# Perceiver layer on eight cores: head products by output tile, value rests spread between the scalings, row sums of wo on ScalarE

## The chip, the cores and the metric

One Trainium2 chip, eight cores. All run the same program at the same time, four on each of the two batch rows, every one for its own 33 query tokens. The metric is the device time of the slowest core in microseconds (us), as the median of several executions. TensorE is called PE in the profile, VectorE DVE, ScalarE ACT, GpSimd POOL, and the queue that issues the loads SP.

## The reference, cut to what matters

```python
x = x + xattn(layernorm(x), ctx, ctx)      # 16 heads of 32, Wq, Wk, Wv, Wo with biases; ctx has 2048 rows
x = x + attn(layernorm(x), W_Q, W_K, W_V)  # for each token: softmax over a head's channels, K^T V, then Q
x = x + ffn(layernorm(x), W_r, W_k, W_v, mu_r, mu_k)   # mix with the token before, sigmoid gate, squared relu

# xattn, end:
out = einsum('bhqk,bhkd->bhqd', softmax(q k^T / sqrt(32)), ctx @ Wv + bv)
return out @ Wo + bo
```

x is (2, 128, 512), ctx (2, 2048, 512), all in float32.

## The kernel before, in words

The width of 512 is four tiles of 128 channels (KT = 4). The 16 heads come in two halves of 8 (HALVES), a half is two output tiles (MPH = 2) of four heads (HPT), and one half's head-and-token columns are HC = 264. Wk is absorbed into the queries, so the logits are context times absorbed queries, and Wv is applied after the weighting: `weighted` sums context rows weighted by the probabilities into u, one PSUM bank for each of the four input tiles; u is scaled by the reciprocal of the sums; `head_output` multiplies by Wv; biases are added; `output_half` multiplies by Wo.

Large products are made of parts: a high part in fp32r or bf16 and rests, each made by ScalarE (a rounding copy, `weight_part`, line 783) and VectorE (a subtraction, `weight_rest` 948, `value_rest` 952, `value_last` 957, `weight_last` 964). GpSimd makes the rests of w_k (1377) and wo's mean columns. This preparation of weights for later stages is put by hand between the steps of the attention. The order on each engine is the order in which its block issues; waits are on semaphores, written by hand.

What the change touches, by time:

- About 91 to 96 us. VectorE subtracts wo's high part for the first half (1158), sums the rows of wo's second half (1159) and goes on with p_lo (1034) and w_q's last parts (964). ScalarE makes p_hi (770), the last two of which wait for TensorE to free a slot. GpSimd waits for the row sums (`wo_sum`), then makes `wo_mean` and `wo_less`; ScalarE adds `wo_less` to wo's second half later (857).
- About 107 to 112 us. VectorE adds the first half's output into the residual (1175, 1176), makes more weight parts, then waits for the feature means of TensorE (336), centres the residual (1181, 1182) and makes two value rests (952).
- About 111 to 116 us. `weighted_last` (533 to 535) finishes the second half bank by bank, six matmuls for a bank, each followed by a count on `pv_last`. VectorE scales every bank as it is done (`u_sb`, 1188), the last in two halves, with one value rest after the first bank and one after the second. Behind the third bank's matmuls TensorE does the head product of input tile 0, for both output tiles (519); after the fourth bank those of input tiles 1 to 3, input tile by input tile.
- About 116 to 119 us. When an output tile is complete (`o_mm`), VectorE adds the bias for two of its heads (1195) and ScalarE for the other two (867), after ScalarE's casts of the value rests. `output_half(1)` (561) multiplies by wo in two banks: outputs 0 and 1, then 2 and 3, each over both input tiles. When a bank is complete (`y_mm`), VectorE makes that half of the centred residual and its parts (1202, 941, 942; count on `cen_split`), for which the key projection (370) waits.
- About 132 to 134 us. While VectorE prepares `xmix` (1295) for the f_k product (346), TensorE runs four matmuls (332) whose result nobody reads.

Of the kernel before, what the change touches and what calls it, by code (L numbers as in the profile page):

```python
# [18 lines left out]
ALU = mybir.AluOpType  # L19
ACT = mybir.ActivationFunctionType  # L20
AX_X = mybir.AxisListType.X

CORES = 8
P = 128
# [3 lines left out]
KT = D // P  # L28
# [6 lines left out]
HPT = P // HD  # L35
CPB = CORES // B
TQ = -(-(LQ + CPB - 1) // CPB)
GC = HPT * TQ
HALVES = 2
MPH = KT // HALVES  # L40
HC = MPH * GC
PAIRS = NKT // 2
SLOTS = 6
TRC = HC // 3
TP = 96
# [8 lines left out]
BIASED = HPT // 2  # L54
# [18 lines left out]
def perceiver(nc, x, consts, wq, wkt, ctx_t, ctx_r, wv, wo, w_q, w_k, w_v, f_k, f_r, f_v, out):  # L73
    with ExitStack() as ctx:
# [6 lines left out]
        def place(name, shape, dt=F32):  # L81
            n = 2 if dt is BF16 else 4
            for k in shape[1:]:
                n *= k
            t = nc.alloc_sbuf_tensor_at(name, shape, dt, offset=at[0])
            at[0] += (n + 31) // 32 * 32
            return t
# [32 lines left out]
        ones_r = place("ones_r", [P, P], F32R)  # L120
# [31 lines left out]
        w_sb = {n: place(n + "_sb", [P, KT, D]) for n in TAIL_WEIGHTS}  # L152
# [52 lines left out]
        a_t = place("a_t", [P, MPH, TP])  # L205
# [4 lines left out]
        wo_sum = place("wo_sum", [P, MPH])  # L210
# [21 lines left out]
        ps = ctx.enter_context(nc.psum_tensor("ps", [P, 8, 512], F32))  # L232
# [89 lines left out]
        def _(pe):  # L322
# [5 lines left out]
            def stay_busy(n, bank):  # L328

                w = w_parts["w_q"]  # L330
                for _ in range(n):
                    pe.matmul(ps[:, bank, :], w[:, 0, 0, 0:P], w[:, 0, 0, :], start=True, stop=True)
# [172 lines left out]
                for kt in range(KT):  # L505
                    head_output(h, kt)

            def head_output(h, kt):
                if kt == 0:
                    pe.wait_ge(in_w["wv"], 16)  # L510
                if h == 0 and kt % 2 == 0:
                    pe.wait_ge(S["u_act"], kt // 2 + 1)
                banks = ((4, 6), (4, 5))[h]
                for i in range(MPH):
                    if h:

                        pe.wait_ge(S["u_dve"], kt + 1 + (i if kt == KT - 1 else 0))
                    m = h * MPH + i
                    last = pe.matmul(ps[:, banks[i], 0:GC], w_sb["wv"][:, kt, m * P:m * P + P], u_sb[:, h, kt, i * GC:(i + 1) * GC],  # L519
                                     start=kt == 0, stop=kt == KT - 1)  # L520
                    if kt == KT - 1 and (h or i == MPH - 1):
                        last.then_inc(S["o_mm"], 1)

            def weighted_last():

                g = HALVES * PAIRS - 1
                pe.wait_ge(S["p_hi_set"], g + 1)
                pe.wait_ge(S["p_lo_set"], g + 1)
                for dt in range(KT):
                    o, d = ps[:, dt, 0:HC], slice(dt * P, dt * P + P)  # L530
                    for i, t in enumerate((NKT - 2, NKT - 1)):
                        hi, lo = p_hi[:, g % SLOTS, i, :], p_lo[:, HALVES - 1, t, :]
                        pe.matmul(o, cr_hi[:, t, d], hi, start=False, stop=False)
                        pe.matmul(o, cr_hi[:, t, d], lo, start=False, stop=False)
                        last = pe.matmul(o, cr_lo[:, t, d], hi, start=False, stop=i == 1)
                    last.then_inc(S["pv_last"], 1)
                    if dt == KT - 2:
                        head_output(1, 0)
                for kt in range(1, KT):
                    head_output(1, kt)  # L540

            def output_half(h):

                if h == 0:
                    pe.wait_ge(S["a_split"], 2)
                    pe.wait_ge(S["wo_last"], 1)
                    for m in range(KT):
                        for part in range(PARTS):
                            o = ps[:, 6, (m * PARTS + part) * TQ:(m + 1) * PARTS * TQ]
                            for i in range(MPH):  # L550
                                last = pe.matmul(o, wo_parts[:, part, i, m * P:m * P + P], upper(a_parts[:, 0:PARTS - part, i, :]),
                                                 start=part == 0 and i == 0, stop=part == PARTS - 1 and i == MPH - 1)
                    last.then_inc(S["y_mm"], 1)
                    return
                pe.wait_ge(S["wo_centred"], MPH)
                for bank, outs in ((7, range(KT // 2)), (2, range(KT // 2, KT))):
                    for i in range(MPH):
                        pe.wait_ge(S["a_set"], HPT + (i + 1) * BIASED)
                        pe.wait_ge(S["a_act"], (i + 1) * (HPT - BIASED))
                        for m in outs:  # L560
                            last = pe.matmul(ps[:, bank, m * TP:(m + 1) * TP], w_sb["wo"][:, MPH + i, m * P:m * P + P], a_t[:, i, :],  # L561
                                             start=i == 0 and m == outs[0], stop=i == MPH - 1 and m == outs[-1])
                    last.then_inc(S["y_mm"], 1)

            def output_mean():

# [71 lines left out]
            for h in range(2):  # L638
                pe.wait_ge(S["cen_split"], h + 1)
                last = project_keys(range(h * KT // 2, (h + 1) * KT // 2))  # L640
# [7 lines left out]
                      start=True, stop=True).then_inc(S["spread_mm"], 1)  # L648
# [8 lines left out]
                      start=True, stop=True).then_inc(S["ksum_mm"], 1)  # L657
# [4 lines left out]
            for part in range(PARTS):  # L662
                pe.matmul(ps[:, 5, :], same[:, :], under[:, part, :, :, :].rearrange("p t j m -> p (t j m)"),
                          start=part == 0, stop=False)
            for part in range(PARTS):
                pe.matmul(ps[:, 6, 0:H], same[:, :], under_last[:, part, :, :].rearrange("p j m -> p (j m)"),
                          start=part == 0, stop=False)
# [8 lines left out]
            for g in range(NG + 1):  # L676
                n = P if g < NG else H
                last = pe.transpose(ps[0:n, 1, g * HD:(g + 1) * HD], v_flat[:, g * P:g * P + n], const[0:HD, C_ID, 0:HD])
# [5 lines left out]
            for g in range(NG):  # L684
                if G_BANKS[g] == 0:
                    pe.wait_ge(S["mean1_set"], 1)
                pe.matmul(ps[:, G_BANKS[g], 0:GW], k_flat[:, g * P:(g + 1) * P], q_flat[:, g * GW:(g + 1) * GW],
                          start=True, stop=True).then_inc(S["g_mm"], 1)
            pe.matmul(ps[0:H, 4, 0:H], k_flat[:, NG * P:NG * P + H], q_flat[:, NG * GW:NG * GW + H],
                      start=True, stop=True).then_inc(S["g_mm"], 1)  # L690

            pe.wait_ge(S["v_copied"], 2)
            for g in range(NG):
                pe.wait_ge(S["g_set"], g + 1)
                last = pe.matmul(ps[:, 5, g * P:(g + 1) * P], v_rows[:, g, :, :].rearrange("p j e -> p (j e)"), g_m[:, g, :],
                                 start=False, stop=g == NG - 1)
# [3 lines left out]
                      start=False, stop=True).then_inc(S["h_mm"], 1)  # L700
# [2 lines left out]
            pe.matmul(ps[:, 0, 0:TQ], avg[:, :], share[:, :], start=True, stop=True).then_inc(S["h_mean"], 1)  # L703


            stay_busy(4, 7)
            pe.wait_ge(in_w["f_k"], 16)
            pe.wait_ge(S["pad_set"], 1)
            pe.wait_ge(S["mix_k"], 1)
# [14 lines left out]
        def _(act):  # L724
# [40 lines left out]
            def high_parts(h, pair):  # L765
                g = h * PAIRS + pair
                act.wait_ge(S["p_set"], g + 1)
                if g >= SLOTS:
                    act.wait_ge(S["pv_mm"], g - SLOTS + 1)
                act.activation(p_hi[:, g % SLOTS, :, :], sc[:, h, 2 * pair:2 * pair + 2, :], ACT.Copy).then_inc(S["p_hi_set"], 1)  # L770
# [66 lines left out]
                act.activation(u_sb[:, 0, o, :], ps[:, 4 + o.start:4 + o.stop, 0:HC], ACT.Copy).then_inc(S["u_act"], 1)  # L837
            weight_part("w_q", 1, 1)
            sum_high(1)
            for pair in range(SLOTS, PAIRS):  # L840
                high_parts(1, pair)
            act.wait_ge(S["wo_rest"], 1)
            act.activation(wo_parts[:, 1, :, :], w_sb["wo"][:, 0:MPH, :], ACT.Copy).then_inc(S["wo_second"], 1)
            act.wait_ge(S["sum_mm"], 1)
# [77 lines left out]
        def _(dve):  # L922
# [27 lines left out]
            def value_rest(kt):  # L950
                dve.wait_ge(part_set["f_v"], kt * 2 // KT + 1)
                dve.tensor_tensor(w_sb["f_v"][:, kt, :], w_sb["f_v"][:, kt, :], w_parts["f_v"][:, 0, kt, :],
                                  ALU.subtract).then_inc(rest_set["f_v"], 1)
# [6 lines left out]
            def weight_last(name, half):  # L960

                o = slice(half * KT // 2, (half + 1) * KT // 2)
                dve.wait_ge(part_set[name], half + 3)
                dve.tensor_tensor(w_parts[name][:, 2, o, :], w_sb[name][:, o, :], w_parts[name][:, 1, o, :], ALU.subtract).then_inc(last_set[name], 1)
# [191 lines left out]
            dve.wait_ge(S["wo_first"], 1)  # L1156
            wo_half = w_sb["wo"][:, 0:MPH, :]
            dve.tensor_tensor(wo_half, wo_half, wo_parts[:, 0, :, :], ALU.subtract).then_inc(S["wo_rest"], 1)
            dve.tensor_reduce(wo_sum[:, :], w_sb["wo"][:, MPH:KT, :], AX_X, ALU.add).then_inc(S["wo_sum"], 1)
            low_parts(1, SLOTS + 1)  # L1160
            for half in range(2):
                weight_last("w_q", half)
            dve.wait_ge(S["sum_mm"], 2)
            link(dve.reciprocal(rs[:, :], ps[:, 7, 0:HC]))
            own_heads()
# [19 lines left out]
            for dt in range(KT):  # L1185
                dve.wait_ge(S["pv_last"], dt + 1)
                for c in ((slice(0, HC),) if dt < KT - 1 else (slice(0, GC), slice(GC, HC))):
                    dve.tensor_tensor(u_sb[:, 1, dt, c], ps[:, dt, c], rs[:, c], ALU.mult).then_inc(S["u_dve"], 1)
                if dt < 2:
                    value_rest(2 + dt)  # L1190
            for i in range(MPH):
                dve.wait_ge(S["o_mm"], 2 + i)
                for j in range(BIASED):
# [162 lines left out]
        def _(pool):  # L1356
# [25 lines left out]
            pool.memset(k_t[:, :, :, :], 0.0).then_inc(S["rows_zero"], 1)  # L1382
            pool.memset(q_t[:, :, :], 0.0).then_inc(S["rows_zero"], 1)

            pool.wait_ge(S["wo_sum"], 1)
            pool.tensor_tensor(wo_mean[:, :, :], over(wo_sum[:, :], P), tiles_over(avg[:, :], MPH),
                               ALU.mult).then_inc(S["wo_mean"], 1)
            pool.tensor_scalar(wo_less[:, :], wo_sum[:, :], -1.0 / D, None, ALU.mult).then_inc(S["wo_less"], 1)
# [87 lines left out]
```

## Time and profile before

| | us |
|---|---|
| median of 3 runs | 145.65 |
| lowest and highest | 145.39, 145.96 |
| the profiled execution | 146.0 |
| its span on the slowest core (core 4) | 144.2 |
| spans of the eight cores | 142.7 to 144.2 |
| TensorE busy | 138.9 |
| VectorE busy | 117.9 |
| ScalarE busy | 89.4 |
| GpSimd busy | 19.5 |

The span goes from the first to the last instruction of a core; what lies between it and the execution's time is launch and end. Times within the profile are from the span's start. Matmul records overlap, since one starts while the one before drains through the array: the distance from start to start is what a matmul costs in a row, and its duration is that plus the way through the array. VectorE's and ScalarE's records overlap a little too. An fp32 matmul is two instructions in the profile.

### The profile page before, as it was taken

The page shows a single profiled execution, that of the slowest core. Times are in us where ns is not written, and L with a number is a line of the kernel's source. Part 1 is how long each engine was busy: PE and PEld are TensorE (multiplying, and loading weights), DVE is VectorE, ACT ScalarE, POOL GpSimd, SP SyncE. Part 2 cuts the span into 40 slices and gives each one's busy share as a digit, 9 for nine tenths or more (in the row PEclk, how much of TensorE's full clock was granted, in tenths as well). Part 3 has the DMA queues.
Part 4 walks back from the last instruction along what each step waited for, and adds up shares of the span by engine and source line. Part 5 has one row for each costly group of instructions (what it writes and reads, how often), then busy time and mean ns, then how long its engine had stood idle before and what let it go on. Part 6 is the DMA issues. An engine that isn't in the chain of part 4 may idle for free.

```text
span 144.2 us, 3119 instructions; the slowest of 8 cores (142.7 to 144.2 us)
## 1 busy us (share of the span) xinstructions
PE 138.9 (96%) x1269; PEld 135.7 (94%) x1270; DVE 117.9 (82%) x216; ACT 89.4 (62%) x155; POOL 19.5 (14%) x38
## 2 busy tenths in 40 slices
PE   7998999999999999999999999999999989999991
PEld 7997999999999999999999999999999979986991
DVE  0439293989689999888999999899999969779874
ACT  4146544967498487851499787355568487985700
POOL 4400000000000000030000002069960100220000
PEclk9999999999999999999999999999999999999998
DMA  4899999999400000007999900062253300000001
GB/s 75 214 297 315 295 338 321 338 323 323 159 2 5 0 0 0 5 0 223 234 323 282 382 16 5 0 195 95 80 216 127 166 0 5 0 5 0 0 5 36
DMA packets 4621, 19.47 MB, mean 135 GB/s; under 512 B 512, under 2 KB 1024, under 8 KB 2816
## 3 DMA queue, kind: packets, MB, share of 16 engines
q1 hardware_dynamic: 4608, 19.28, 41.9%
q8 instruction: 10, 0.16, 0.5%
q14 instruction: 3, 0.02, 0.1%
HBM read 19.15 MB, written 0.13 MB: 134 GB/s over the span
## 4 chain that ended last, share of the span: by engine, by line
PE 85%; DMA 5%; DVE 4%; SPq 1%; issue 1%; ACT 0%; ACTq 0%
PE ps L483 10%; PE ps L489 10%; PE ps L418 10%; PE ps L422 10%; PE ps L426 10%; PE ps L484 10%; DMA ct_raw<-in_ctx_t 5%; PE ps L346 5%; PE ps L358 3%; PE ps L519 3%; PE ps L561 1%; PE ps L370 1%; PE ps L394 1%; PE ps L576 1%; DVE ct_lo L995 1%
## 5 line engine op out<-in xcount | busy, mean ns | idle before, releaser
L483 PE MATMUL ps<-p_hi,cr_hi 128*128 128x264 f32 x120 | 30.8, 287 | 0.0
L484 PE MATMUL ps<-p_hi,cr_lo 128*128 128x264 f32 x120 | 30.4, 284 | 0.0
L484 PEld LDWEIGHTS ps<-p_hi,cr_lo 128*128 128x128 f32 x120 | 22.6, 189 | 0.0
L483 PEld LDWEIGHTS ps<-p_hi,cr_hi 128*128 128x128 f32 x120 | 22.6, 188 | 0.0
L757 ACT ACTIVATE sc<-ps 128x264 f32<-128x264 f32 x32 | 12.4, 389 | 12.5 <-PE ps L426 10.4
L418 PE MATMUL ps<-qp_hi,ct_hi 128*128 128x264 f32 x120 | 19.8, 286 | 0.0
L489 PE MATMUL ps<-p_lo,cr_hi 128*128 128x264 f32 x120 | 19.5, 285 | 0.0
L422 PE MATMUL ps<-qp_hi,ct_lo 128*128 128x264 f32 x120 | 19.5, 284 | 0.0
L426 PE MATMUL ps<-qp_lo,ct_hi 128*128 128x264 f32 x120 | 19.5, 284 | 0.0
L489 PEld LDWEIGHTS ps<-p_lo,cr_hi 128*128 128x128 f32 x120 | 16.6, 188 | 0.0
L422 PEld LDWEIGHTS ps<-qp_hi,ct_lo 128*128 128x128 f32 x120 | 16.6, 188 | 0.0
L418 PEld LDWEIGHTS ps<-qp_hi,ct_hi 128*128 128x128 f32 x120 | 16.5, 188 | 0.0
L426 PEld LDWEIGHTS ps<-qp_lo,ct_hi 128*128 128x128 f32 x120 | 16.5, 188 | 0.0
L770 ACT ACTIVATE p_hi<-sc 128x528 fp32r<-128x528 f32 x16 | 10.3, 641 | 7.6 <-PE ps L489 7.5
L995 DVE TENSOR_TENSOR ct_lo<-ct_raw,ct_hi 128x1024 fp32r<-128x1024 f32 (+1 forms) x10 | 9.9, 1010 | 3.1 <-ACT ct_hi L742 2.9
L1034 DVE TENSOR_TENSOR p_lo<-sc,p_hi 128x528 fp32r<-128x528 f32 x16 | 11.3, 706 | 0.9 <-ACT p_hi L770 0.4
L763 ACT ACTIVATE sc<-sc 128x528 f32<-128x528 f32 x16 | 9.9, 634 | 1.2 <-DVE sc L1030 1.2
L1011 DVE TENSOR_TENSOR top<-top,sc 128x528 f32<-128x528 f32 x12 | 8.5, 705 | 2.4 <-ACT sc L757 2.4
L1001 DVE TENSOR_TENSOR cr_lo<-cr_raw,cr_hi 128x1024 fp32r<-128x1024 f32 x8 | 9.8, 1223 | 0.8 <-ACT cr_hi L746 0.6
L1030 DVE TENSOR_TENSOR sc<-sc,shift 128x1056 f32<-128x1056 f32 x8 | 10.0, 1254 | 0.1
L742 ACT ACTIVATE ct_hi<-ct_raw 128x1024 fp32r<-128x1024 f32 (+1 forms) x9 | 8.3, 918 | 1.7 <-DMA ct_raw<-in_ctx_t 1.6
L1043 DVE TENSOR_TENSOR acc<-acc,sc 128x528 f32<-128x528 f32 x12 | 8.4, 703 | 0.1
(232 smaller groups left out, 255.8 us busy)
## 6 DMA issues: line engine op xcount, KB each, us to landing
cr_raw<-in_ctx_r SPq DMA_DIRECT2D x4, 1024.0 KB, 23.2
ct_raw<-in_ctx_t SPq DMA_DIRECT2D x2, 1024.0 KB, 15.5
wq_sb<-in_wq SPq DMA_DIRECT2D x4, 256.0 KB, 6.8
wkt_sb<-in_wkt SPq DMA_DIRECT2D x4, 256.0 KB, 8.3
ct_raw<-in_ctx_t SPq DMA_DIRECT2D x4, 256.0 KB, 8.0
ct_raw<-in_ctx_t SPq DMA_DIRECT2D x2, 512.0 KB, 10.7
w_q_sb<-in_w_q SPq DMA_DIRECT2D x1, 1024.0 KB, 6.8
w_k_sb<-in_w_k SPq DMA_DIRECT2D x1, 1024.0 KB, 10.6
```

Of the source, the lines that this page charges most:

```text
L418: pe.matmul(o, ct_hi[:, t, kt, :], qp_hi[:, kt, c], start=kt == 0, stop=False)
L422: pe.matmul(o, ct_lo[:, t, kt, :], qp_hi[:, kt, c], start=False, stop=False)
L426: last = pe.matmul(o, ct_hi[:, t, kt, :], qp_lo[:, kt, c], start=False, stop=kt == KT - 1)
L483: pe.matmul(o, cr_hi[:, t, d], hi, start=t == 0, stop=False)
L484: pe.matmul(o, cr_lo[:, t, d], hi, start=False, stop=False)
L489: last = pe.matmul(o, cr_hi[:, t, d], lo, start=False, stop=t == NKT - 1)
L757: act.activation(sc[:, h, t, :], ps[:, n % 2, 0:HC], ACT.Copy).then_inc(S["s_set"], 1)
L763: act.activation(src, src, ACT.Exp, scale=SCALE).then_inc(S["p_set"], 1)
L770: act.activation(p_hi[:, g % SLOTS, :, :], sc[:, h, 2 * pair:2 * pair + 2, :], ACT.Copy).then_inc(S["p_hi_set"], 1)
L995: dve.tensor_tensor(ct_lo[:, o, :, :], ct_raw[:, o, :, :], ct_hi[:, o, :, :].bitcast(F32), ALU.subtract).then_inc(S["ct_lo_set"], 1)
L1030: dve.tensor_tensor(o, o, tiles_over(shift[:, h, :], 4), ALU.add).then_inc(S["sub_set"], 1)
L1034: dve.tensor_tensor(p_lo[:, h, 2 * pair:2 * pair + 2, :], sc[:, h, 2 * pair:2 * pair + 2, :], p_hi[:, (h * PAIRS + pair) % SLOTS, :, :].bi ...
```

## The change

Five edits:

1. The head products after the last bank run output tile by output tile: input tiles 1, 2, 3 for output tile 0, then for output tile 1.
2. The projection waits for output tile 0's biases, does outputs 0, 1 and 2 of that input tile, then waits for tile 1; outputs 0 and 1 are complete after five matmuls, 2 and 3 after eight.
3. The value rests 2 and 3 stand after the second and third bank's scaling, not after the first and second.
4. The row sums of wo's second half are made by two ScalarE copies in place with an accumulated output, between its last two p_hi; VectorE's reduction goes, and one of its w_q parts moves ahead of p_lo.
5. Of the four unread matmuls of 512 columns two stay, and three in fp32r of 66, 96 and 128 columns follow.

```diff
-            def head_output(h, kt):
+            def head_output(h, kt, tiles=range(MPH)):
...
-                for i in range(MPH):
+                for i in tiles:
...
-                for kt in range(1, KT):
-                    head_output(1, kt)
+                for i in range(MPH):
+                    for kt in range(1, KT):
+                        head_output(1, kt, (i,))
...
-                for bank, outs in ((7, range(KT // 2)), (2, range(KT // 2, KT))):
-                    for i in range(MPH):
-                        pe.wait_ge(S["a_set"], HPT + (i + 1) * BIASED)
-                        pe.wait_ge(S["a_act"], (i + 1) * (HPT - BIASED))
-                        for m in outs:
-                            last = pe.matmul(ps[:, bank, m * TP:(m + 1) * TP], w_sb["wo"][:, MPH + i, m * P:m * P + P], a_t[:, i, :],
-                                             start=i == 0 and m == outs[0], stop=i == MPH - 1 and m == outs[-1])
-                    last.then_inc(S["y_mm"], 1)
+                pe.wait_ge(S["a_set"], HPT + BIASED)
+                pe.wait_ge(S["a_act"], HPT - BIASED)
+
+                def output(i, m):
+                    return pe.matmul(ps[:, 7 if m < KT // 2 else 2, m * TP:(m + 1) * TP], w_sb["wo"][:, MPH + i, m * P:m * P + P],
+                                     a_t[:, i, :], start=i == 0 and m % 2 == 0, stop=i == MPH - 1 and m % 2 == 1)
+
+                for m in range(KT // 2 + 1):
+                    output(0, m)
+                pe.wait_ge(S["a_set"], HPT + MPH * BIASED)
+                pe.wait_ge(S["a_act"], MPH * (HPT - BIASED))
+                output(1, 0)
+                output(1, 1).then_inc(S["y_mm"], 1)
+                output(1, 2)
+                output(0, 3)
+                output(1, 3).then_inc(S["y_mm"], 1)
...
-            stay_busy(4, 7)
+            stay_busy(2, 7)
+            for n in (2 * TQ, TP, P):
+                pe.matmul(ps[:, 7, 0:n], ones_r[:, :], ones_r[:, 0:n], start=True, stop=True)
...
-            for pair in range(SLOTS, PAIRS):
-                high_parts(1, pair)
+            high_parts(1, SLOTS)
+            for i in range(MPH):
+                row = w_sb["wo"][:, MPH + i, :]
+                act.activation(row, row, ACT.Copy, accum_out=wo_sum[:, i:i + 1]).then_inc(S["wo_sum"], 1)
+            high_parts(1, SLOTS + 1)
...
-            dve.tensor_reduce(wo_sum[:, :], w_sb["wo"][:, MPH:KT, :], AX_X, ALU.add).then_inc(S["wo_sum"], 1)
+            weight_last("w_q", 0)
             low_parts(1, SLOTS + 1)
-            for half in range(2):
-                weight_last("w_q", half)
+            weight_last("w_q", 1)
...
-                if dt < 2:
-                    value_rest(2 + dt)
+                if 0 < dt < KT - 1:
+                    value_rest(1 + dt)
...
-            pool.wait_ge(S["wo_sum"], 1)
+            pool.wait_ge(S["wo_sum"], MPH)
```

On VectorE, around the scaling of the second half's banks (u_sb), before:

```order
L1182 TENSOR_TENSOR res_cen<-res,std 128x132
L952 TENSOR_TENSOR f_v_sb<-f_v_sb,f_v_parts 128x512 x2
L1188 TENSOR_TENSOR u_sb<-ps,rs 128x264
L952 TENSOR_TENSOR f_v_sb<-f_v_sb,f_v_parts 128x512
L1188 TENSOR_TENSOR u_sb<-ps,rs 128x264
L952 TENSOR_TENSOR f_v_sb<-f_v_sb,f_v_parts 128x512
L1188 TENSOR_TENSOR u_sb<-ps,rs 128x264
L1188 TENSOR_TENSOR u_sb<-ps,rs 128x132 x2
L1195 TENSOR_TENSOR a_t<-ps,x_cols 32x33 x4
```

and now:

```order
L1195 TENSOR_TENSOR res_cen<-res,std 128x132
L966 TENSOR_TENSOR f_v_sb<-f_v_sb,f_v_parts 128x512 x2
L1201 TENSOR_TENSOR u_sb<-ps,rs 128x264 x2
L966 TENSOR_TENSOR f_v_sb<-f_v_sb,f_v_parts 128x512
L1201 TENSOR_TENSOR u_sb<-ps,rs 128x264
L966 TENSOR_TENSOR f_v_sb<-f_v_sb,f_v_parts 128x512
L1201 TENSOR_TENSOR u_sb<-ps,rs 128x132 x2
L1208 TENSOR_TENSOR a_t<-ps,x_cols 32x33 x4
```

The third and fourth value rest (f_v_sb) have each moved behind one more scaling. On TensorE, from the head products after the last bank to the first matmul of the key projection, with the semaphores that each waits for, before:

```order
L519 MATMUL ps<-u_sb,wv_sb 128x132 [waits u_dve] x6
L561 MATMUL ps<-a_t,wo_sb 128x96 [waits a_act,a_set,wo_centred]
L561 MATMUL ps<-a_t,wo_sb 128x96
L561 MATMUL ps<-a_t,wo_sb 128x96 [waits a_act,a_set]
L561 MATMUL ps<-a_t,wo_sb 128x96
L561 MATMUL ps<-a_t,wo_sb 128x96 [waits a_act,a_set]
L561 MATMUL ps<-a_t,wo_sb 128x96
L561 MATMUL ps<-a_t,wo_sb 128x96 [waits a_act,a_set]
L561 MATMUL ps<-a_t,wo_sb 128x96
L370 MATMUL ps<-cen_parts,w_k_parts 128x99 [waits cen_split,lasts_w_k,parts_w_k]
```

and now:

```order
L519 MATMUL ps<-u_sb,wv_sb 128x132 [waits u_dve] x6
L561 MATMUL ps<-a_t,wo_sb 128x96 [waits a_act,a_set,wo_centred]
L561 MATMUL ps<-a_t,wo_sb 128x96 x2
L561 MATMUL ps<-a_t,wo_sb 128x96 [waits a_act,a_set]
L561 MATMUL ps<-a_t,wo_sb 128x96 x4
L370 MATMUL ps<-cen_parts,w_k_parts 128x99 [waits cen_split,lasts_w_k,parts_w_k]
```

Three matmuls stand ahead of the wait for input tile 1 instead of two, and nothing waits behind it. The six head products have the same rows in both, as only their tiles have changed places.

## Rows read from the trace of the kernel before

**Rows 1.** The page, busy time, share of the span and instructions of an engine.

```profile
PE 138.9 (96%) x1269; PEld 135.7 (94%) x1270; DVE 117.9 (82%) x216; ACT 89.4 (62%) x155; POOL 19.5 (14%) x38
```

**Rows 2.** The chain of waits, 94 to 120 us: start us, us, what.

```profile
95.12 1.80 PE ps L519 x16
...
113.50 0.69 PE ps L519 x4
...
114.92 1.33 PE ps L519 x10
...
116.33 0.28 ACT a_t L867
...
116.93 0.14 issue
117.07 2.16 PE ps L561 x16
...
119.27 0.75 PE ps L370 x15
```

**Rows 3.** Timeline of VectorE: start us, us, line, operation, [idle before <- releaser].

```profile
93.01 1.22 DVE L1159 TENSOR_REDUCE wo_sum<-wo_sb 128x2 f32<-128x1024 f32 x1
...
105.76 2.19 DVE L964 TENSOR_TENSOR f_r_parts<-f_r_sb,f_r_parts 128x1024 bf16<-128x1024 f32 x1
...
109.93 1.22 DVE L964 TENSOR_TENSOR f_r_parts<-f_r_sb,f_r_parts 128x1024 bf16<-128x1024 f32 x1
111.07 0.29 DVE L1181 TENSOR_REDUCE std<-ps 128x33 f32<-128x132 f32 x1
...
111.72 1.29 DVE L952 TENSOR_TENSOR f_v_sb<-f_v_sb,f_v_parts 128x512 f32<-128x512 f32 x2
112.93 0.42 DVE L1188 TENSOR_TENSOR u_sb<-ps,rs 128x264 f32<-128x264 f32 x1
113.28 0.68 DVE L952 TENSOR_TENSOR f_v_sb<-f_v_sb,f_v_parts 128x512 f32<-128x512 f32 x1
...
114.22 0.68 DVE L952 TENSOR_TENSOR f_v_sb<-f_v_sb,f_v_parts 128x512 f32<-128x512 f32 x1
114.82 0.83 DVE L1188 TENSOR_TENSOR u_sb<-ps,rs 128x264 f32<-128x264 f32 x3
...
118.38 0.23 DVE L1202 TENSOR_TENSOR cen_parts<-res_cen,ps 128x66 f32<-128x66 f32 x1 [0.55 <-PE ps L561]
...
118.90 0.23 DVE L942 TENSOR_TENSOR cen_parts<-cen_parts 128x66 f32<-128x66 f32 x1
```

**Rows 4.** Timeline of ScalarE.

```profile
93.27 0.65 ACT L770 ACTIVATE p_hi<-sc 128x528 fp32r<-128x528 f32 x1 [2.05 <-PE ps L489]
...
107.86 1.32 ACT L857 ACTIVATE wo_sb<-wo_sb,wo_less 128x512 f32<-128x512 f32 x2
...
114.93 1.06 ACT L783 ACTIVATE f_v_parts<-f_v_sb 128x1024 bf16<-128x1024 f32 x1 [0.82 <-DVE f_v_sb L952]
```

**Rows 5.** Timeline of TensorE, feature means and the last matmuls of the third and fourth bank.

```profile
109.42 0.39 PE L336 MATMUL ps<-res,avg 128*128 128x132 f32 x2
...
113.17 0.28 PE L535 MATMUL ps<-p_hi,cr_lo 128*128 128x264 f32 x1
...
114.64 0.28 PE L535 MATMUL ps<-p_hi,cr_lo 128*128 128x264 f32 x1
```

**Rows 6.** Timeline of GpSimd, rests of w_k.

```profile
97.61 3.43 POOL L1377 TENSOR_TENSOR w_k_sb<-w_k_sb,w_k_parts 128x512 f32<-128x512 f32 x3 [1.13 <-DVE w_q_parts L964]
...
104.72 2.14 POOL L1377 TENSOR_TENSOR w_k_sb<-w_k_sb,w_k_parts 128x512 f32<-128x512 f32 x1
```

**Rows 7.** Timelines of TensorE and VectorE, unread matmuls and the f_k operand.

```profile
132.42 1.03 PE L332 MATMUL ps<-w_q_parts 128*128 128x512 bf16 x4
133.10 0.30 DVE L1295 TENSOR_TENSOR xmix<-cen_parts,mix 128x132 f32<-128x132 f32 x1
133.54 0.66 PE L346 MATMUL ps<-xmix,f_k_sb 128*128 128x96 f32 x4
```

## The prediction

> **What bounds the kernel now.** I read the page's busy shares first: TensorE is busy for 96% of the span and VectorE for 82% [rows 1]. So nearly every microsecond is TensorE's, and a change that removes no matmul can only gain where TensorE stands still or waits for its operands. The chain of waits, read next over the end of the second attention half, shows where that is [rows 2]. The head product of input tile 0 (line 519) starts at 113.50, the others run to 116.25, where the tenth of the last twelve ends, then ScalarE's bias additions (line 867) start at 116.33, and the projection (line 561) starts only at 117.07. Its sixteen instructions take 2.16 us, and the key projection (line 370) starts at 119.27. Each fp32 matmul is two instructions here; where nothing waits, they follow each other at 0.11 us (1.80 over 16).
>
> The timelines of the other engines say who is late. TensorE is ready for the first head product one step after the matmul at 113.17, at 113.29 [rows 5], but VectorE scales u tile 0 only at 112.93 to 113.35, although the bank it needs was complete at 111.99 (banks take six matmuls, 0.73 us: the third ends at 113.45, so the second at 112.72 and the first at 111.99). VectorE was occupied with two value rests until then [rows 3]. At the other end, ScalarE's cast of the f_v rests runs from 114.93 to 115.99, and waited for VectorE's last value rest, 114.22 to 114.90 [rows 3, 4]. After that stage every core runs 25.0 us (core 4: 144.2 less 119.27), so what counts is when the key projection starts.
>
> **Row sums of wo on ScalarE.** VectorE loses one reduction of 1.22 us, 93.01 to 94.23 [rows 3]. ScalarE gets two activations of 128x512. The nearest row is its own pair of that size with a bias, 1.32 us [rows 4]; without the bias it should be no more, with the accumulator perhaps 0.2 more. They go ahead of a cast that waited 2.05 us for TensorE until 93.27 [rows 4], so 1.3 to 1.5 us is hidden; were the cover gone, the cast, the second wo part and the copies of the sums would each come as much later, and VectorE's reciprocals wait for the last. Before anything on GpSimd waits for the sums, they are done some 1.5 us earlier than now.
>
> On VectorE the 1.2 us should travel down the queue, which is nearly without idle time. It is taken in where VectorE must wait for TensorE: the feature means end at 109.81 [rows 5], and what hangs on them now takes 0.65 us up to 111.72 and 1.29 us for the two value rests [rows 3]. So these could end at 109.85 + 0.65 + 1.29 = 111.79, 1.2 us earlier than now, and in time for the u tile at 112.03. What can eat the saving: at 105.76 a VectorE subtraction took 2.19 us instead of the 1.22 of the same operation at 109.93, while GpSimd's subtraction of 104.72 took 2.14 instead of a third of 3.43 [rows 3, 6]. One stood while the other ran. Two such blocked instructions on VectorE in the new order, should they come, would take 2 x 0.97 us and with it the whole saving; the saving may be anything from 0 (GpSimd's work lands elsewhere on VectorE) to 1.2 us; I take 1.0, because GpSimd's work hangs on VectorE's and moves with it.
>
> That is what the Trainium skill states (SBUF — State Buffer, "Who interferes with whom"): a VectorE instruction with two SBUF inputs and a GpSimd instruction that reads SBUF lock each other out for a whole instruction. By that rule the trace agrees; alone it would have the gain hang on which instruction starts first, which is the first rival below.
>
> A saving of 0.5 us is enough for what follows: u1 can't start before its bank's end at 112.72, and right behind today's u0 it would start at 113.28 at the latest.
>
> **Value rests spread between the scalings.** VectorE now does u0, u1, rest, u2, rest, u3 in two halves. From its rows (u 0.35 from start to start, 112.93 to 113.28, a rest 0.60, 114.22 to 114.82) and TensorE's bank ends (111.99, 112.72, 113.45) I get: u0 112.03, u1 112.76, rest 113.10, u2 113.70, rest 114.04 to 114.72, u3 from 114.68. TensorE's first head product then no longer waits: 0.21 us of gap and 0.08 us of a slow second instruction go, and the last bank ends at 114.63 instead of 114.92 [rows 2, 5]. So u3's halves come at 114.68 and 114.88, ending at 114.96 and 115.16, instead of 115.44 and 115.64 [rows 3]. ScalarE's cast can start at 114.75 instead of 114.93: only 0.18 earlier, since the last value rest has a later place in the queue.
>
> **Head products tile by tile.** After the last bank (next start 114.47) TensorE does input tiles 1, 2 of output tile 0 (four instructions, to 114.92), waits some 0.1 us for u3, pays 0.1 us of restart, and ends output tile 0 at 115.50, against 116.24 [rows 2]. Output tile 1 ends at 116.17. VectorE's half of the bias additions can start at 115.54 and is done early. ScalarE's half waits for the cast, 114.75 + 1.06 = 115.81; it starts there instead of at 116.33, and its first two (0.59 us up to the issue at 116.93 [rows 2]) are done at 116.39. With the same 0.14 us of issue [rows 2] the projection starts at **116.53, 0.54 us earlier**.
>
> **Projection in the new order.** Sixteen instructions without a wait would take 15 x 0.11 + 0.05 of restart + 0.28 for the last, 2.0 us; they take 2.16, so the wait for input tile 1 before the fifth costs 0.16. After the change six instructions stand ahead of that wait, 0.72 us, so it is reached at 117.25; ScalarE's second tile is done at 117.00. No wait is left. The first half of the outputs is complete with the tenth instruction, not the eighth, 0.22 us later in the row: 0.54 + 0.16 - 0.22 = 0.48, so at 117.86 instead of 118.34. The second half ends at 118.53 instead of 119.23. The key projection waits for VectorE's three steps after the first half, which now take 0.75 us, 118.38 to 119.13 [rows 3]; they end at 118.65, and with the 0.14 us of issue it starts at **118.79 instead of 119.27: 0.48 us**. The second half's three steps end at 119.41, before TensorE needs them (0.98 us after its start). All later waits hang on this start, so I carry 0.48 us to the end.
>
> **Filler matmuls.** Four of 512 columns become two, and three of 66, 96 and 128 columns in fp32r. Before, the four run from 132.42 at 0.215 us each, and have left the array by 133.30; the f_k matmul starts at 133.54, because its operand is finished at 133.40 [rows 7]. So the filler holds nothing up now. No row has so narrow an fp32r matmul: from below three at 0.11 us (the weight load's pace), ending at 133.20; from above the 264-column pace of 0.12 us four times over for 290 columns, 0.54 us, ending at 133.39. Both end before the operand; I take 0, range 0 to 0.1 us of loss.
>
> **Sum.** Saved 0.48 us, filler 0. The profiled execution took 146.0 us for its span of 144.2, and lies 0.35 us over the median of 145.65; I subtract from the median: **145.17 us**, 0.33% less. Differences within 0.5% (0.73 us) a measurement of this kernel can hardly tell from none.
>
> **Rivals.**
> - *The saving on VectorE is eaten* (0.15). For it: the two blocked instructions of rows 3 and 6. Against: VectorE's queue and GpSimd's shift together. The place is VectorE's queue ahead of 111.72. If nothing arrives, u0 stays at 112.93 and u1 follows at 113.28, u3's rest to 114.56, the cast to 115.28 to 116.34, the additions start at 116.33 as now, and the fifth matmul ahead of the first result costs 0.06 us more than the lost wait gives: the key projection starts at 119.33. With the filler's worst 0.1 the time is **145.8**, slower than before. It decides from 0.5 us of saving downwards, in proportion, and turns into a loss below about 0.05.
> - *The row sums cost ScalarE more than they free* (0.03). The Trainium skill (ScalarE: Activation LUTs, "Rules for kernel authors") says that additions belong on VectorE, not ScalarE. Here the rows give nearly the same price, 1.32 against 1.22, and ScalarE has 2.05 us idle. If the pair cost twice its neighbour, 2.6 us, the cast at 93.27 would come 0.6 us late. At worst that comes off VectorE's 1.2 us, and the 0.6 left are still enough: 145.2.
> - *ScalarE's cast is not what is waited for* (0.15). If VectorE does the last rest ahead of 114.04, or the cast is shorter, output tile 0's end at 115.50 decides: the additions start at 115.56, the projection at 116.30, key projection at 118.55. That is 0.7 us: **144.95**. The row of rests and bank ends above speaks against it.
> - *The change does more downstream* (0.07): the earlier second half (0.70 us) frees VectorE's value_last and ScalarE's table load and casts of the residual, should one of them be waited for later. I see none that is: at most the 0.70, 144.95.
> - My forecast: 0.60.
>
> **Chances and range.** Faster by over 0.5% needs 144.92 or less: about half of the two better rivals, and the scatter of a median (three runs before lie between 145.39 and 145.96) on my own 0.48: 0.26. Slower by over 0.5% (above 146.38) no case gives; scatter and the unseen, 0.04. The same: 0.70. The range goes from the better rivals less scatter, 144.7, to the first rival, 145.8.
>
> **What would show it.** In the new profile: the reduction gone from VectorE, its value rests ending near 111.8 to 112.0 and u0 at 112.03; the first head product with no gap; a_t's additions on ScalarE right behind the cast, near 115.8; the projection's first start 0.5 us earlier and without a gap inside; the key projection 118.8; 25.0 us from there to the end; the f_k matmul still right behind its operand. It is wrong if VectorE's rests still end at 113.0, if the additions wait for TensorE, or if the 25.0 us change.

## The result, and the profile after

The changed kernel's median is 145.39 us against 146.19 us for the kernel before, 22 executions of each; as a ratio 0.9953, 95% interval 0.9931 to 0.9974. That is 0.4 to 1.0 us, by the middle 0.7; the forecast was 0.48, ratio 0.9967, inside the interval. The medians are of all executions; the ratios here and below compare fast ones alone, without those in which a die or the whole run was some per cent slower. Measured again, beside four other versions, the same kernel came to 0.9978 (0.9940 to 1.0016).

The page of the changed kernel (core 0, span 143.3 us) has VectorE 1.0 us less busy and ScalarE 1.1 us more than [rows 1]:

```profile
PE 137.8 (96%) x1270; PEld 135.1 (94%) x1271; DVE 116.9 (82%) x215; ACT 90.5 (63%) x159; POOL 19.5 (14%) x38
```

Cores and runs differ by more than the gain in when they reach this stage, so I count from the first matmul of the last banks, the one of line 533 in both kernels. Here it is in the timeline of TensorE, of the kernel before (core 4):

```profile
111.11 0.29 PE L533 MATMUL ps<-p_hi,cr_hi 128*128 128x264 f32 x1
```

and of the changed kernel:

```profile
110.65 0.29 PE L533 MATMUL ps<-p_hi,cr_hi 128*128 128x264 f32 x1
```

**Row sums, VectorE and ScalarE.** VectorE's timeline of the changed kernel, with the rests, the scalings and the three steps of line 1215 on:

```profile
92.56 1.64 DVE L978 TENSOR_TENSOR w_q_parts<-w_q_sb,w_q_parts 128x1024 bf16<-128x1024 f32 x1
...
104.17 2.18 DVE L978 TENSOR_TENSOR f_r_parts<-f_r_sb,f_r_parts 128x1024 bf16<-128x1024 f32 x1
...
110.13 1.30 DVE L966 TENSOR_TENSOR f_v_sb<-f_v_sb,f_v_parts 128x512 f32<-128x512 f32 x2
111.57 0.43 DVE L1201 TENSOR_TENSOR u_sb<-ps,rs 128x264 f32<-128x264 f32 x1
112.31 0.43 DVE L1201 TENSOR_TENSOR u_sb<-ps,rs 128x264 f32<-128x264 f32 x1 [0.30 <-PE ps L535]
112.66 0.68 DVE L966 TENSOR_TENSOR f_v_sb<-f_v_sb,f_v_parts 128x512 f32<-128x512 f32 x1
113.25 0.42 DVE L1201 TENSOR_TENSOR u_sb<-ps,rs 128x264 f32<-128x264 f32 x1
113.60 0.68 DVE L966 TENSOR_TENSOR f_v_sb<-f_v_sb,f_v_parts 128x512 f32<-128x512 f32 x1
114.22 0.50 DVE L1201 TENSOR_TENSOR u_sb<-ps,rs 128x132 f32<-128x132 f32 x2
...
117.49 0.23 DVE L1215 TENSOR_TENSOR cen_parts<-res_cen,ps 128x66 f32<-128x66 f32 x1 [0.59 <-PE ps L561]
```

The two rests start 0.52 us ahead of the first matmul of the banks (110.13 less 110.65), where they started 0.61 us behind it (111.72 less 111.11, [rows 3]): 1.13 us earlier. The blocked subtraction is still there, 2.18 us instead of 2.19, as GpSimd's work moved along with VectorE's. At 92.56 another one is blocked, beside GpSimd's product for wo's mean:

```profile
92.08 1.04 POOL L1399 TENSOR_TENSOR wo_mean<-wo_sum,avg 128x256 f32<-128x256 f32 x1 [4.13 <-ACT wo_sb L854]
```

Before the change that product stood beside the same rests of w_q, 2.2 us later: it ran for 1.00 us from 94.31, and the two VectorE subtractions from 94.76 took 2.77 us together, against 1.64 and 1.21 now. So little was added. ScalarE's timeline:

```profile
90.67 0.61 ACT L854 ACTIVATE wo_sb<-wo_sb 128x512 f32<-128x512 f32 x1
91.19 0.19 ACT L854 ACTIVATION_READ_ACCUMULATOR wo_sb<-wo_sb 128x1 f32 x1
91.29 0.62 ACT L854 ACTIVATE wo_sb<-wo_sb 128x512 f32<-128x512 f32 x1
91.81 0.18 ACT L854 ACTIVATION_READ_ACCUMULATOR wo_sb<-wo_sb 128x1 f32 x1
92.82 0.65 ACT L781 ACTIVATE p_hi<-sc 128x528 fp32r<-128x528 f32 x1 [0.82 <-PE ps L489]
...
114.31 1.06 ACT L794 ACTIVATE f_v_parts<-f_v_sb 128x1024 bf16<-128x1024 f32 x1 [1.79 <-DVE f_v_sb L966]
115.39 1.20 ACT L881 ACTIVATE a_t<-ps,x_cols 32x33 f32<-32x33 f32 x4
```

The pair takes 1.32 us from 90.67 to 91.99, with an instruction of its own that reads the accumulator; the cast behind it still waits 0.82 us for TensorE.

**The critical stage.** The chain of waits of the changed kernel:

```profile
112.31 0.43 DVE u_sb L1201
112.74 0.60 DVE f_v_sb L966
113.34 0.34 DVE u_sb L1201
113.68 0.61 DVE f_v_sb L966
114.29 0.02 issue
114.31 0.80 ACT f_v_parts L794
115.11 0.28 issue
115.39 0.28 ACT a_t L881
...
115.99 0.14 issue
116.13 1.34 PE ps L561 x10
...
118.25 0.14 issue
118.39 1.62 PE ps L370 x38
```

Before, TensorE's head products led to the additions [rows 2]. Now VectorE's second scaling, the two rests after it and ScalarE's cast of the last rest do. The table counts from the first matmul of the banks. Down to the start of the key projection they are the same on the cores of a kernel within 0.02 us, but for core 3 of the profile before, which is 0.22 us later from u0 on; from there to the end the cores lie between 24.95 and 25.06 us.

| us from the banks' first matmul | before | forecast | changed |
|---|---|---|---|
| u0 starts | 1.82 | 0.92 | 0.92 |
| first head product | 2.39 | 2.18 | 2.18 |
| last bank complete | 3.81 | 3.52 | 3.52 |
| last rest ends | 3.79 | 3.61 | 3.62 |
| cast ends | 4.88 | 4.70 | 4.72 |
| ScalarE's additions start | 5.22 | 4.70 | 4.74 |
| projection starts | 5.96 | 5.42 | 5.47 |
| VectorE's three steps start | 7.27 | 6.79 | 6.84 |
| projection's last matmul ends | 8.12 | 7.42 | 7.47 |
| key projection starts | 8.16 | 7.68 | 7.73 |
| from there to the end | 24.95 | 25.0 | 24.95 |

**The filler.** TensorE's timeline of the changed kernel:

```profile
131.55 0.60 PE L332 MATMUL ps<-w_q_parts 128*128 128x512 bf16 x2
131.79 0.64 PE L717 MATMUL ps<-ones_r 128*128 128x66 f32 x3
132.66 0.66 PE L346 MATMUL ps<-xmix,f_k_sb 128*128 128x96 f32 x4 [0.23 <-DVE xmix L1308]
```

The f_k product waits for its operand as before, 14.27 us after the key projection in both kernels.

### The profile page after: what moved, and what is told of

Its sections match the earlier page's. It is cut to its first block, busy times and chain, and to the rows that moved or that the text cites. A ratio compares the mean times of both kernels' runs of the same rounds, so it can differ in the third digit from the quotient of the medians.

```text
span 143.3 us, 3122 instructions; the slowest of 8 cores (142.1 to 143.3 us)
## 1 busy us (share of the span) xinstructions
PE 137.8 (96%) x1270; PEld 135.1 (94%) x1271; DVE 116.9 (82%) x215; ACT 90.5 (63%) x159; POOL 19.5 (14%) x38
## 4 chain that ended last, share of the span: by engine, by line
PE 79%; DMA 7%; DVE 4%; SPq 4%; ACT 2%; issue 1%; DVEq 0%
PE ps L483 10%; PE ps L489 10%; PE ps L484 10%; PE ps L422 10%; PE ps L426 10%; PE ps L418 9%; DMA ct_raw<-in_ctx_t 7%; PE ps L346 5%; PE ps L358 3%; SPq L288 2%; SPq L281 1%; PE ps L370 1%; PE ps L519 1%; PE ps L394 1%; PE ps L561 1%
```

## Experiments

Theory A was that VectorE's 1.1 us make the whole gain, that the spreading of the rests makes ScalarE's cast the thing waited for, and that the new tile orders are then worth nothing. The rival, B, was that the new orders bring the gain, alone or together with the row sums. Times below are from the first matmul of the banks to the key projection, as in the table (8.16 before, 7.73 changed). Theory A's first two parts hold; the last holds only as long as the rests are spread, as the versions below show.

### Row sums back on VectorE

```diff
-            for i in range(MPH):
-                row = w_sb["wo"][:, MPH + i, :]
-                act.activation(row, row, ACT.Copy, accum_out=wo_sum[:, i:i + 1]).then_inc(S["wo_sum"], 1)
...
+            dve.tensor_reduce(wo_sum[:, :], w_sb["wo"][:, MPH:KT, :], AX_X, ALU.add).then_inc(S["wo_sum"], 1)
```

> The changed kernel with the row sums back on VectorE, the rest of the change kept. Theory A: VectorE's rests end 1.1 us later again, u0 starts at 1.82, the cast ends at 5.23, the additions start at 5.22, the key projection at 8.2 from the first matmul of the last banks, against 8.15 before: no gain left, 0.06 us of loss. Rival B (the new orders gain by themselves): key projection at 7.9 or earlier.

Measured: u0 at 1.82, the cast ends at 5.22, additions at 5.24, key projection at 8.23; ratio to the kernel before 1.0005 (0.9987 to 1.0024). Without the row sums' move nothing is gained, and 0.07 us of the stage is lost.

### Row sums alone on ScalarE

The same edit, made to the kernel before.

> The kernel before with the row sums of wo alone moved to ScalarE (and w_q's part with them), nothing else. Theory A: this part makes the whole gain. First head product at 2.18, output tile 0 at 4.65, additions at 4.71, key projection at 7.64 to 7.67 from the first matmul of the last banks: 0.5 us less than before (8.15), as little or less than the changed kernel (7.73). Rival B (the gain needs all parts together): key projection at 7.9 to 8.15.

Measured: first head product at 2.18, additions at 4.75, key projection at 7.69; ratio 0.9977 (0.9950 to 1.0005). This one part gives 0.47 us of the stage, more than all five together. Here the cast is not what the additions wait for. TensorE's and ScalarE's timelines (core 2):

```profile
113.22 0.29 PE L533 MATMUL ps<-p_hi,cr_hi 128*128 128x264 f32 x1
...
116.15 1.06 ACT L783 ACTIVATE f_v_parts<-f_v_sb 128x1024 bf16<-128x1024 f32 x1 [1.05 <-DVE f_v_sb L955]
117.97 1.20 ACT L870 ACTIVATE a_t<-ps,x_cols 32x33 f32<-32x33 f32 x4 [0.76 <-PE ps L519]
```

The cast ends at 3.99, and the additions wait 0.76 us for the head product in its old order.

### One row sum on each engine

```diff
-            for i in range(MPH):
+            for i in range(1):
                 row = w_sb["wo"][:, MPH + i, :]
...
             weight_last("w_q", 0)
+            dve.tensor_reduce(wo_sum[:, 1:2], w_sb["wo"][:, MPH + 1:KT, :], AX_X, ALU.add).then_inc(S["wo_sum"], 1)
```

> The changed kernel with one of the two row sums back on VectorE, the other on ScalarE: VectorE saves about 0.55 instead of 1.12 us. Theory A (0.5 us is all that is used): u0 at 1.3 instead of 0.92, yet first head product at 2.18, cast's end at 4.72 and key projection at 7.73, as in the changed kernel. Rival B (the gain goes with the saving): key projection at 7.95.

Measured, in one execution: u0 at 1.29, first head product at 2.18, cast's end at 4.72, key projection at 7.73. VectorE's second half microsecond buys nothing, as TensorE's banks are then what it waits for.

### Head products and projection in the old order

```diff
-                for i in range(MPH):
-                    for kt in range(1, KT):
-                        head_output(1, kt, (i,))
+                for kt in range(1, KT):
+                    head_output(1, kt)
```

and the projection's loops of the kernel before.

> The changed kernel with head products and projection in the old order of tiles. Theory A: the cast ends at 4.72 and sets the additions, as output tile 0 is complete at 4.65; projection at 5.47, with its inner wait back, first half complete two instructions sooner: key projection at 7.67, as the changed kernel (7.73) or 0.06 earlier. Rival B (the order of tiles carries a good part of the gain): additions at 5.0 or later, key projection at 8.0 or later.

Measured: tile 0 of the head products releases the additions at 4.69, and the cast ends at 4.72, so both are there at nearly the same time; additions at 4.75, key projection at 7.69; ratio 0.9956 (0.9928 to 0.9984). In the changed kernel the two new orders cost 0.04 us. And it is level with the row sums alone (7.69), from which it differs up to here by the spread rests only: while the head product is late, spreading costs nothing and gives nothing.

### Value rests in their old places

```diff
-                if 0 < dt < KT - 1:
-                    value_rest(1 + dt)
+                if dt < 2:
+                    value_rest(2 + dt)
```

> The changed kernel with one part undone: value rests 2 and 3 stand again behind the first and second bank's scaling. Theory A (ScalarE's cast of the last rest is what the projection waits for; the spreading of the rests makes it late by itself once the row sums are off VectorE): counted from the first matmul of the last banks, the cast ends at 4.0 us instead of 4.72, output tile 0's head products end at 4.4, ScalarE's bias additions start there instead of at 4.74, the projection starts at 5.20 instead of 5.47, the key projection at 7.45 instead of 7.73; 0.28 us less than the changed kernel, 0.70 less than the kernel before. Rival B (the spreading is what frees the head products, as the order of the edits suggests): the first head product waits again (2.4 instead of 2.18), u3 comes late, and the key projection starts at 7.9 or later, slower than the changed kernel.

Its timeline of TensorE and ScalarE (core 5):

```profile
110.20 0.29 PE L533 MATMUL ps<-p_hi,cr_hi 128*128 128x264 f32 x1
...
113.13 1.06 ACT L794 ACTIVATE f_v_parts<-f_v_sb 128x1024 bf16<-128x1024 f32 x1 [1.06 <-DVE f_v_sb L966]
114.71 1.20 ACT L881 ACTIVATE a_t<-ps,x_cols 32x33 f32<-32x33 f32 x4 [0.52 <-PE ps L519]
...
115.44 2.00 PE L561 MATMUL ps<-a_t,wo_sb 128*128 128x96 f32 x16 [0.15 <-ACT a_t L881]
```

The cast ends at 3.99, and the additions wait 0.52 us for TensorE's head product, until 4.51; key projection at 7.50, 0.23 us earlier than in the changed kernel. The head product is as early as there (2.18). So the spreading is a loss of 0.23 us once the row sums are off VectorE and the head products run tile by tile. Ratio 0.9956 (0.9935 to 0.9977), and 0.9963 (0.9923 to 1.0003) the second time:

> The changed kernel with the value rests in their old places, once more. From the stage (key projection at 7.50 against 8.15 before): 0.65 us below the kernel before, ratio 0.9955, 0.23 us below the changed kernel.

### Only the head products in the new order

The value rests and the projection as in the kernel before, row sums, filler and head products as changed.

> The changed kernel with the rests in their old places and the projection in its old order, so that of the orders only the head products' is new. Theory A: as with the old rests, the additions start at 4.50 and the projection at 5.24 from the first matmul of the last banks; with two instructions fewer ahead of the first complete half, VectorE's three steps start at 6.55 instead of 6.60, and the key projection at 7.44 instead of 7.50: 0.29 us less than the changed kernel, the new projection order costs 0.06. Rival B (the new order saves the inner wait, which is worth more): key projection at 7.60 or later.

Measured: additions at 4.50, projection at 5.24, VectorE's three steps at 6.55 instead of 6.60, key projection at 7.44, the shortest stage of all. The ratio was 0.9985 (0.9954 to 1.0017), which does not fit the stage, so it ran once more:

> The changed kernel with the rests in their old places and the projection in its old order, once more. From the stage (7.44): 0.71 us below the kernel before, ratio 0.995, level with old_rests. If its first ratio of 0.9985 was the device and not scatter, it stays above 0.998 although the stage is as short.

Again 7.44, and ratio 0.9939 (0.9895 to 0.9984). The two intervals overlap from 0.9954 to 0.9984. As the stage is 7.44 in both profiles, the difference of the two values lies outside of it. Against the row sums alone (7.69) the head products by output tile bring 0.25 us: this new order is worth something, as long as the last rest is early.

### The changed kernel beside them

> The changed kernel once more, beside the versions below on one chip. From the stage it should be 0.42 us below the kernel before: ratio 0.997. If the first measurement (0.9953) held more than the stage shows, the ratio stays at 0.995.

Ratio 0.9978 (0.9940 to 1.0016), between the stage's 0.997 and no change; the stage is 7.73 again. By device time alone none of the last three versions can be told from another.

### Six wide unread matmuls

```diff
-            stay_busy(2, 7)
+            stay_busy(6, 7)
```

> The changed kernel with six wide unread matmuls ahead of the three narrow ones instead of two, 0.86 us more. Theory A (the filler's cover is the 0.35 us that its last matmul ends ahead of the operand): the f_k product starts 0.45 to 0.5 us later, 14.7 to 14.8 us after the key projection instead of 14.27. Rival B (the filler hides wholly): 14.27.

Measured, in one execution: 14.73 us from key projection to f_k product, 0.46 more for four matmuls of 0.215 us, so some 0.40 us of them found room. From there to the first reading of the last product (line 1353) it is 6.83 instead of 6.91, probably because more of the operands lie ready.

### The old four

```diff
-            stay_busy(2, 7)
-            for n in (2 * TQ, TP, P):
-                pe.matmul(ps[:, 7, 0:n], ones_r[:, :], ones_r[:, 0:n], start=True, stop=True)
+            stay_busy(4, 7)
```

> The changed kernel with the four wide unread matmuls back. Theory A (the edit of the filler costs and gives nothing): f_k product 14.27 us after the key projection, granted clock whole through the f_k product on all cores, ratio as the changed kernel's. Rival B (the shorter filler lets the clock fall in some executions, or the longer one costs): ratio differs by 0.002 or more.

Measured: 14.27 us, the granted clock whole until the last matmul on every core, ratio 0.9959 (0.9931 to 0.9988) beside 0.9978 (0.9940 to 1.0016) of the changed kernel. No difference to be seen.

### No unread matmuls there

```diff
-            stay_busy(2, 7)
-            for n in (2 * TQ, TP, P):
-                pe.matmul(ps[:, 7, 0:n], ones_r[:, :], ones_r[:, 0:n], start=True, stop=True)
```

> The changed kernel without any of the five unread matmuls between the mean of the share and the f_k product: TensorE stands for 1.0 us there. Theory A: the f_k product starts 14.27 us after the key projection, as before, granted clock whole to the end, 6.91 us from there to the last stage's sums, time as the changed kernel. Rival B (the idle time costs the clock): granted clock at half after it, f_k's matmuls at 0.21 us instead of 0.11, 6.91 grows to 9 or more.

Ratio 1.0108 (1.0043 to 1.0172), from four executions: a loss of about 1.6 us against the kernel before. Its core 1, stretches of the timeline with TensorE's busy time, granted clock and DMA:

```profile
131.00:133.60 2.60, 1.53 (x13) 1.00 0.00 0
133.60:137.10 3.50, 3.50 (x20) 0.52 0.00 0
137.10:142.00 4.90, 4.87 (x118) 1.00 0.01 3
```

and its timeline of TensorE on the same core:

```profile
131.27 0.41 PE L712 MATMUL ps<-share,avg 128*128 128x33 f32 x2
132.63 0.66 PE L346 MATMUL ps<-xmix,f_k_sb 128*128 128x96 f32 x4 [0.96 <-DVE xmix L1305]
133.13 0.42 PE L336 MATMUL ps<-sq,avg 128*128 128x132 f32 x2
133.38 4.89 PE L346 MATMUL ps<-xmix,f_k_sb 128*128 128x96 f32 x28
```

TensorE stood for 0.96 us, and 1.1 us after it had started again the granted clock fell to half (1.2 instead of 2.4 GHz) for 3.4 us. The 28 instructions took 4.89 us instead of 3.26; from the f_k product to the first reading of the last product it is 8.49 us instead of 6.91. This hit cores 1, 4 and 6, on core 4 0.5 us after the restart; the other five stood just as long and show a whole clock and 6.91 us. In the three other executions, of which there is no trace, seven, five and three cores have a mean clock below 0.99; of the 46 of the changed kernel and of the one with the four wide matmuls, 37 have no such core, seven have one and two have four. One such core sets the time of all. Of this run's two theories A failed, and B held in kind on three cores of the eight profiled, with 8.49 us where it had 9 or more.

## Why the prediction was right, and where it missed

*Row sums.* The 1.0 us that the forecast took off VectorE's queue measured 1.13. The two rests end at 111.43 (110.13 and 1.30), ahead of the first scaling at 111.57. That scaling starts at 0.92, as forecast. The row-sum pair on ScalarE was put at 1.3 to 1.5 us and took 1.32, hidden as said. That all of the gain hangs on this part, the argument of the first rival, is shown from both sides: 8.23 without it, 7.69 with it alone. The saving that is enough was put at 0.5 us; 0.53 (u0 at 1.29 instead of 1.82) gave the full gain. The price that the first rival put on a lost saving was right too: key projection at 119.33, which is 8.22 from the banks, against 8.23 with the sums back on VectorE.

*The lock between VectorE and GpSimd.* The first rival (0.15) did not come: one subtraction at 104.17 is blocked as the one of [rows 3] was, and what moved moved together. The prediction's reading of the old trace missed the second blocked place, beside wo's mean, which is in both. The rule of the Trainium skill (SBUF — State Buffer, "Who interferes with whom") held in both traces (2.19 and 2.18 us for a 1.22 us subtraction), and made no difference.

*ScalarE against VectorE for sums.* The Trainium skill's advice (ScalarE: Activation LUTs, "Rules for kernel authors") speaks of the price of an instruction, and the prices are as near as forecast, 1.32 against 1.22. What decided was that ScalarE stood waiting and VectorE did not.

*Rests and head products.* The head product's gap went, 0.21 + 0.08 us: last bank complete at 3.52 against 3.81. The prediction wrote this under the spreading of the rests, but the row sums alone do it (first head product at 2.18 there too). The cast, not the head product, sets the additions, as forecast, so the third rival did not come.

*The step that was not drawn.* The prediction had the cast "only 0.18 earlier, since the last value rest has a later place in the queue", output tile 0's end at 115.50 against the cast's 115.81, and a projection whose inner wait gives 0.16 and whose order costs 0.22, but it added all parts up to one gain. The runs show the projection's new order as a loss of 0.06 us (7.50 against 7.44), which is that difference. They show the spreading as a loss of 0.23 (7.73 against 7.50) beside the new head products and as nothing beside the old (7.69 and 7.69), and the head products by output tile as a gain of 0.25 (7.69 to 7.44) that the spreading takes away again. The third rival's path, additions at 4.45 and key projection at 7.44 from the banks, is nearly what the kernel with the rests in their old places does, 4.50 and 7.50. The numbers were in the working; asking what the change would be without each part would have given it.

*Sizes.* The stage gained 0.43 us, not 0.48. Of the 0.05 the cast's end makes 0.02 (4.72, not 4.70) and the start of ScalarE's additions 0.02, as they come behind the cast's end, where I let them start with it; the rest is in hundredths behind. The projection itself came as forecast: no gap inside, 2.00 us from its first start to its last end.

*Device time.* The ratio's middle, 0.7 us, is more than the stage's 0.43, and that it lies above the forecast is not the prediction's merit. Between 27 us and the end nothing else in the two profiles differs: the stretch from the accumulated sums (line 499) to the banks is 16.64 us in both, from key projection to the end 24.95. What is left lies in the first 27 us and in scatter; the second measurement, 0.9978, speaks for scatter.

*Filler.* No cost and no gain was right for this edit. The three narrow matmuls lie between the forecast's bounds of 0.33 and 0.54 us: their starts are 0.22 and 0.13 us apart, which with as much again for the last is an estimate of 0.48 us, and the last has left the array 0.23 us ahead of the f_k product. That they hold the clock was not in the prediction.

## What to carry to other kernels

When a queue gets room, ask again which reordering still serves: a part that moves work behind a critical step to free it can become a loss as soon as that step is free anyway, and undoing one part at a time finds it (here 7.44 us against 7.73, a gain of 0.72 where the change had 0.43). Undo them in pairs too: the spread rests hid what the new order of head products was worth. Judge such parts by one stage counted from a common instruction, whose length here agreed within 0.02 us between cores and runs of a kernel, but for one core, while device ratios of the same kernel moved by 0.0007 to 0.0046. Matmuls that nobody reads may be what holds the clock: look at every core before removing them.

## What the runs showed of the hardware

- Half a clock on some cores only. After 0.96 us without a matmul three of eight cores fell to half the clock for 3.4 us, 0.5 to 1.1 us after TensorE had started again, and lost 1.6 us each; after 0.23 us without, in the two profiles of the changed kernel, none did.
- The start of a core can weigh more than the change. In the second profile of the changed kernel the first context product waited 1.23 us for its operand on core 3:

```profile
12.58 0.39 PE L434 MATMUL ps<-qp_hi,ct_hi 128*128 128x264 f32 x1 [1.23 <-DVE ct_hi L1006]
```

  and on core 4 it started without a wait:

```profile
10.62 0.36 PE L434 MATMUL ps<-qp_hi,ct_hi 128*128 128x264 f32 x1
```

  Core 3's span is 145.0 us, core 4's 143.5. The operand is made from the first context tile, whose load took 9.03 us on core 3. Of the 1.96 us between the two starts 1.40 are left at the banks' first matmul (112.26 and 110.86), and the spans differ by three times the stage's gain. In the first profile of the changed kernel no core starts that late (10.06 to 11.07 us).
- Reading ScalarE's accumulator is an instruction of its own, 0.18 to 0.19 us. It starts while the ACTIVATE of 0.61 us still runs, and the next one starts 0.10 us behind it (91.19 and 91.29).
